# One extra bf16 matmul ahead of each pair's product in the attention stage of a graph network kernel

### What does this kernel compute?

```python
e = leaky_relu(eh[src] + ee + et[dst], negative_slope=0.2)
e_max = segment_max(e, dst, num_segments=N)
ex = exp(e - e_max[dst])
denom = segment_sum(ex, dst, num_segments=N)
a = ex / denom[dst]
msg = ft[src] * a[:, :, None]            # 8 heads of 32
rst = segment_sum(msg, dst, num_segments=N)
```

### What does the change do?

Ahead of each pair's product, behind its waits, one more matmul: the pair's one-hot, read as the upper two-byte halves of its float32 values, times the one-hots of the group's first four pairs, 512 columns, into the whole bank that the product overwrites.

```diff
                             if b % 2 == 0:
                                 pe.wait_ge(sums_added.h, 8 * q + b // 2 + 1)
+                            pe.matmul(ps[4 + b % 4][:].rearrange("p (j n) -> p j n", n=P), upper(hot[:])[:, u, b, :], upper(hot[:])[:, u, 0:4, :], start=True, stop=True)
                             mm = pe.matmul(ps[4 + b % 4][:, 0:HCOLS], hot[:, u, b, :], rows[:, u, b, :], start=True, stop=True)
                             if b % 2:
                                 mm.then_inc(summed.h, 1)
```

### Where does the old version spend its time?

The page is one execution under the profiler, slowest core; times in us unless marked ns, Lnnn a source line. Parts: engine busy times, 40 slices in busy tenths (PEclk is TensorE's granted clock), DMA queues, the critical chain, the costliest instruction groups (busy, mean ns, idle before and its releaser), DMA issues. The chain is left out here.

```text
span 7375.3 us, 128045 instructions
## 1 busy us (share of the span) xinstructions
PE 5385.0 (73%) x37157; PEld 4254.2 (58%) x37158; DVE 3013.4 (41%) x7211; ACT 2584.2 (35%) x6664; POOL 3433.1 (47%) x3696
## 2 busy tenths in 40 slices
PE   3188888877888777877887709999435666667499
PEld 2166666665666555655665608999324455445466
DVE  7333333333333333333333412222345677667821
ACT  5333333333333332333333304444113344333121
POOL 0266666656666665666666280000355666554000
PEclk6599999989898998999999759999666777777599
DMA  2466666655555554555555431111343333332100
GB/s 80 133 160 159 161 161 160 159 156 137 142 143 142 142 142 135 146 150 149 151 150 149 126 135 34 36 36 36 101 122 84 92 93 93 90 90 75 48 15 20
DMA packets 512984, 835.55 MB, mean 113 GB/s; under 512 B 207309, under 2 KB 357446, under 8 KB 512678
## 3 DMA queue, kind: packets, MB, share of 16 engines
q0 software_dynamic: 209424, 640.25, 32.5%
q1 hardware_dynamic: 303382, 193.44, 8.6%
HBM read 722.42 MB, written 110.95 MB: 113 GB/s over the span
## 5 line engine op out<-in xcount | busy, mean ns | idle before, releaser
L954 POOL DMA_INDIRECT rows<-node_limbs,psrc x2496 | 2360.1, 946 | 1585.3 <-PE ps L1220 548.9
L1218 PE MATMUL ps<-rows,hot 128*128 128x257 bf16 x12480 | 1917.3, 282 | 539.5 <-issue 334.1
L1013 DVE TENSOR_TENSOR shared<-shared,ps 128x257 f32 x2496 | 1056.4, 423 | 2320.4 <-PE ps L1220 1323.8
L1218 PEld LDWEIGHTS ps<-rows,hot 128*128 128x128 bf16 x12480 | 1206.6, 100 | 936.6 <-issue 544.4
L1220 PE MATMUL ps<-rows,hot 128*128 128x257 bf16 x7488 | 1317.9, 282 | 120.8 <-issue 118.9
L2077 POOL DMA_INDIRECT rows<-attn_table,psrc x832 | 787.3, 946 | 569.6 <-PE ps L2382 237.7
L1220 PEld LDWEIGHTS ps<-rows,hot 128*128 128x128 bf16 x7488 | 754.4, 101 | 268.6 <-issue 156.3
L2382 PE MATMUL ps<-rows,hot 128*128 128x264 f32 x1664 | 644.7, 545 | 274.7 <-issue 105.0
L1131 ACT ACTIVATE away<-iota_f,pdl 128x128 f32<-128x128 f32 x2496 | 758.8, 386 | 104.5 <-remote 54.2
L2382 PEld LDWEIGHTS ps<-rows,hot 128*128 128x128 f32 x1664 | 410.7, 263 | 421.9 <-issue 208.1
L2199 DVE TENSOR_TENSOR sums<-sums,ps 128x264 f32 x832 | 356.8, 429 | 240.0 <-remote 124.7
(11 more groups left out here) (434 smaller groups left out, 5910.8 us busy)
## 6 DMA issues: line engine op xcount, KB each, us to landing
rows<-node_limbs,psrc POOLq DMA_INDIRECT x2496
feat<-in_edge_attr_dram SPq DMA_DIRECT2D x832, 32.0 KB
node_limbs<-limbs SPq DMA_DIRECT2D x99, 196.0 KB, 3.7
slot_rows<-zeros SPq DMA_DIRECT2D x108, 128.0 KB
feat<-slot_rows SPq DMA_DIRECT2D x106, 128.0 KB
slot_out<-feat SPq DMA_DIRECT2D x106, 128.0 KB, 1.9
rows<-attn_table,psrc POOLq DMA_INDIRECT x832
node_limbs<-limbs SPq DMA_DIRECT2D x12, 784.0 KB, 3.6
```

Of the source, the lines that this page charges most:

```text
L954: g.indirect_dma_start(rows[:, n % RING, :], None, tables[k % 2], bass.IndirectOffsetOnAxis(ap=psrc[:, n:n + 1], axis=0)).then_inc(row_sem ...
L1013: v.tensor_tensor(row, row, ps[banks(k, i)[h * G + b]][:, 0:F + 1], ALU.add).then_inc(added.h, 1)
L1218: pe.matmul(ps[cycle[s]][:, 0:F + 1], hot[:, 2 * half + h, b, :], rows[:, s, 0:F + 1], start=True, stop=True)
```

### How fast was the old version?

| what | value |
|---|---|
| median of three runs (7373.4 to 7389.78) | 7385.72 us |
| time of the profiled execution | 7377.78 us |
| span of the profiled execution | 7375.3 us |
| TensorE matmul busy, whole span | 5385.0 us (73%) |
| products L2382, first and last start | 5578.0 and 6860.8 us |
| L2382 matmuls: instructions (two a pair), mean of one | 1664, 545 ns |
| additions L2199: count, mean of one | 832, 429 ns |
| gathers L2077: count, mean of one | 832, 946 ns |
| GCN overwritten matmuls L1218: count, mean of one | 12480, 282 ns |

### What happened to the run time?

About level: a run takes 0.18% more time than it did.

The changed kernel takes 7393.18 us (median of 24 runs, 7384.53 to 7399.75) against 7379.47 us for the kernel before (24 runs, 7358.54 to 7391.81). The ratio is 1.0018, 95% interval 1.0011 to 1.0024: 14 us slower, or 0.27 us in each of the 51 groups behind the first. The forecast was 7305 us. In the two traces the attention stage, from the first messages to the last addition, takes 1295.7 us against 1286.5, and the rest of the program 6090.9 us against 6088.7.

What follows compares the result with a forecast made beforehand. No engine is full: TensorE and VectorE, each 70% busy, wait in turn, about 24.7 us a group. Gains of 3.7 and 0.4 less 1.6 us net 2.5, taken as 1.6; over 51 groups about 80 us: 7305 us, range 7235 to 7430.

Steps and rivals of the forecast that it cites:

- The clock will rise: Attention stage: 512 extra columns a pair lift TensorE's granted clock from 0.79 to near 0.95.
- VectorE's two waits of 3.7 us: VectorE waits 2.32 us for products 4 and 5 and 1.41 us for the spread peaks, read as TensorE running late.
- the gain of 4.1 us a group: With a clock near 0.95: the two waits of 3.7 us and some 0.4 us of the last products' latency.
- The low clock lies on the path: Attention stage: TensorE runs about half of the time at 1.2 GHz, and this slow clock delays the stage.
- The extra columns cost 1.6 us a group: 512 columns a pair, 0.3 to 0.5 us each, 16 times a group, a third on the path: 1.6 us.
- The way to the slower side: Clock stays at 0.76, extra matmuls add 3 us a group: 7540 us at worst, 7450 if it rises a little; slower 0.26.

### Why was the prediction wrong?

**The main cause: the waits that a faster TensorE was to shorten are not set by TensorE's clock but by the gathers.** The attention stage goes in groups of 16 pairs. GpSimd gathers the rows of a pair, VectorE scales them to messages, TensorE makes the pair's product, and VectorE adds it to the sums; between them TensorE does small matmuls of the softmax, the last of which (the spread peaks) VectorE reads too. In each group VectorE stands still for 2.3 us ahead of its fifth addition and for 1.0 us ahead of the read of the spread peaks, 3.3 of 25.1 us. With 768 of the 832 gathers left out of the kernel before (its products then work on stale rows) the first wait fell to 0.39 us, the second vanished, and the kernel took 7210.91 us instead of 7378.52, at a granted clock of 0.82 against 0.78. With the gathers in, VectorE goes on 2.1 us (fifth addition) and 2.3 us (peaks) after the start of GpSimd's last gather, in the median. Before the change the last matmul of the product ahead of the first wait started at the full clock in 44 of 48 groups, and the last small matmul ahead of the second in 45, so there was nearly nothing for the clock to give. The extra matmuls raised the clock of the stage from 0.78 to 0.87 (5900 to 6500 us), and both waits stayed: 2.51 and 1.29 us. What made the kernel slower is the time of the extra columns: without the gathers they cost 29 us, at a clock of 0.93 instead of 0.82; with the gathers in the change cost 14 us.

GpSimd in the kernel before, around the end of VectorE's first wait (6011.78):

```profile
6009.50 0.95 POOL L2077 DMA_INDIRECT rows<-attn_table,psrc  x1 [0.30 <-issue]
6012.02 0.94 POOL L2077 DMA_INDIRECT rows<-attn_table,psrc  x1 [1.57 <-remote]
```

Point by point:

- *The clock will rise.* Right: the time spent at 1.2 GHz in the stage fell from 47% to 25%. I had reckoned with a clock near 0.95; it was 0.85 to 0.90. The Trainium skill, page "TensorE: Matmul & The Clock Gate", section "Why this matters for your kernels", tells readers to keep TensorE busy to stay at the full rate. The trace agrees on the clock; the time did not follow it here, with 14 us more.
- *VectorE's two waits of 3.7 us are TensorE running behind its records at the low clock.* This is the step that failed, and with it the gain of 4.1 us a group, nearly all of which was these two waits: they measured 3.3 us in the mean before the change and 3.8 us after it. The drawn ends do not show when TensorE's signal arrives, and I filled the gap with the clock. The timeline of before had what speaks against it: the two products ahead of the 2.32 us wait took 1.16 us, which is the full clock, and 0.24 us behind the wait's end (6011.78) GpSimd, idle for 1.57 us until then, started its next gather. The Trainium skill, page "Perfetto Trace Analysis", section "Per-engine timelines", says that a matmul's end is estimated and the raising of its semaphore lies outside the drawn window. The trace agrees: from the start of the last small matmul of the spread peaks to the raising of their semaphore it takes up to 3.0 us here, and at most 0.24 us without gathers.
- *The low clock lies on the path.* Mostly not. In the kernel before, the products of pairs 0 to 3 spend 52 to 94% of their time at 1.2 GHz and those of pairs 6 to 13 40 to 74%, but those of pairs 4 and 5, ahead of the long wait, 13 and 10%. VectorE reads the first ones only after its 4.5 us of message scaling: from the end of the first half of the messages to the first addition it takes 3.39 us where that stretch is at the full clock (3 groups) and 3.41 us where at least four fifths of it are at the low one (26 groups). Behind pairs 6 to 13 the gap ahead of addition 12 fell from 0.40 to 0.24 us with the change, which is little beside 4.1 us.
- *The extra columns cost 1.6 us a group, a third of them on the path.* With the gathers out, where nothing else covers it, the extra matmuls took the kernel from 7210.91 to 7240.07 us, 0.57 us in each of 51 groups, the gain of the clock already taken off. The wait ahead of the fifth addition grew by 0.48 us there; two extra matmuls with their products follow each other at 0.67 us instead of 0.45, so two of them are 0.44 us. With 0.21 us more ahead of addition 14 that is 0.7 us of longer waits, less than half of what I had put. VectorE's node maxima, a step of the softmax that reads TensorE's results, took 0.28 us less; I put that down to the clock, and no run shows it alone. With the gathers in, the net cost is 0.27 us a group.
- *The way to the slower side: the extra matmuls stand behind the waits and fill no pause, 7450 to 7540 us.* The sign was right, the size four times too large or more. It was tied to a clock that fails to rise; the kernel became slower though the clock rose. With twice the extra matmuls the clock is 0.93 and the time 7447.07 us. That the measured 7393.18 us lies within the range, 7235 to 7430 us, is luck: the range was that wide for the slower side, and the way was forecast as faster.

What stays open is the division of the 14 us among the pairs. With the extra matmul ahead of eight pairs only (0 to 3 and 6 to 9) the kernel took 7389.13 us, ahead of all but the first two 7397.32 us, ahead of the first two alone 7379.95 us: neither a place nor the number of columns explains all three. The means per group show why they need not add up. Extra matmuls ahead of the first two products alone put the fifth addition off by 0.43 us; the node maxima and the gaps ahead of additions 12 and 14 shrink by 0.59 us together, the wait for the spread peaks grows by 0.31 us, and the group is 0.19 us longer. Sparing the first two products brings the fifth addition forward by 0.27 us, and the node maxima become 0.50 us longer. The part of the program that none of these kernels changes varied by 10 us between their traces, as much as the differences in question. It is also open what in a gather holds the semaphore: its descriptors' work on GpSimd, its transfers, or GpSimd's wait behind it. The runs took all of them away together, and none of them shows whether the signal alone is late or the last write of the products too. For the signal speaks that three of them, from matmuls drawn up to 1.7 us apart, were raised within 0.12 us.

### What carries over to other kernels?

A low granted clock is worth mending only where an engine waits for a matmul that is in progress at that clock; set the wait's end against TensorE's drawn end at both clocks first, and where the distance does not change with the clock, look for another engine with a constant distance to it. If several engines that wait for TensorE go on at nearly the same moment, at a fixed distance from a gather's start, suspect the gathers and not the clock; taking the gathers out for one run shows what they cost. Matmuls that only keep the clock up were paid for here, behind the waits: 29 us without gathers and 14 us with them. No run put them into the pauses ahead of the waits.

### What did the runs show of the hardware that was not expected?

- While GpSimd issues indirect gathers of 128 rows of 1056 bytes, 1.25 us apart, the semaphore of the spread peaks comes up to 3.0 us after the start of the last matmul; five of VectorE and ScalarE come, in the changed kernel, 0.01 us after their instruction's end in every group. In the last three groups of both kernels, behind the last gather, it comes after 0.23 us. In one group of the changed kernel (6000.40 us) the semaphores of the spread peaks, of a transpose drawn 0.04 us behind them and of a product whose last matmul is drawn 1.70 us behind it were raised within 0.12 us. Without gathers the delay is 0.23 us in the mean and the same at a clock of 0.82 and 0.93.
- The attention stage loses more to the gathers than the higher clock gave in any run: 3.4 us of a 25.1 us period, 168 us in all, go when the gathers are left out.
- At the full clock an extra matmul of 512 bf16 columns puts 0.22 us between the products that it stands ahead of; in both kernels the wait of every fourth group, at the loop's turn, is some 2.7 to 2.9 us longer ahead of the messages.
